# Layer 0 attention of a two-layer AdaLN kernel: score products by pairs of head groups, four probability buffers, contexts two steps behind

## Chip, cores and metric

One core of a Trainium2 chip. The metric is the device time of one execution in microseconds; lower is better. All times below are from one profiled execution, or from timed runs where that is said.

## What is computed

Two transformer layers over x of shape 8 x 256 x 256 (batch, tokens, channels), each with adaptive layer norm, attention, and a feed-forward part; layer 1's feed-forward is a mixture of 16 experts (6 per token) with a shared expert. The change concerns layer 0's attention alone:

```python
q = rope((x @ Wq).reshape(B, T, 32, 8)); k = rope((x @ Wk).reshape(B, T, 8, 8)); v = x @ Wv   # 8 key/value heads
k, v = repeat(k, 4), repeat(v, 4)                     # 4 query heads share one key/value head
scores = where(causal, -inf, einsum("bhtd,bhsd->bhts", q, k))
attn = softmax(scores / sqrt(8)); ctx = einsum("bhts,bhsd->bthd", attn, v); out = ctx @ Wo
```

T is 256 and a head has 8 channels, so one batch row has 8 groups g (one key/value head and its 4 query heads) and scores of 256 x 256 for each of 32 heads.

## The kernel before, in words

Five engines run programs of their own, written out by hand: TensorE (`pe`), VectorE (`dve`), ScalarE (`act`), GpSimd (`po`, POOL in the profile) and SyncE (`sp`, DMA issue). They meet only by semaphores; `wait(eng, sem, b, per, n)` (L139) waits until turn b has raised the semaphore n times. There is no planner: the order of the lines in each engine's program is the order of its work.

Layer 0 runs in 8 turns (`layer0_turns`, L443), one for each batch row `ia`. A turn computes the attention of row `ia`, and beside it the feed-forward part of row `jf = ia - 1`, layer 1's attention of row `c1 = ia - 2` and layer 1's norm and routing of row `c2 = ia - 3`. The pieces of these other rows are placed between the steps of the attention by small tables (`PE0_MAX`, `PE0_CTX`, `DVE0`, `DVE0_CTX`, `ACT0_CTX`, `POOL0_CTX`, L463 to L468): `gu` and `down` are the large products of the feed-forward part, `tanh`, `high`, `tile` its steps on ScalarE, VectorE and POOL (hidden tiles 0 to 7).

A turn has two stages. In the first the maxima of the scores are found (`scores(n)` on TensorE, L1810, with four row groups of 24 rows in four banks; `maxima(n)` on VectorE, L1230). In the second, which the change touches, the scores are made again in transposed form, keys on partitions, with the maximum already taken off by two additional rows. For each group g, in step g of a loop over 8:

- TensorE writes SPA (PSUM banks 0 and 1, 1024 columns) with two products of 512 columns (L1902: keys 0 to 127 against query heads 0, 1 and then 2, 3), and SPB (bank 2, 512 columns) with one (L1907: keys 128 to 255 against the later half of the queries of all four heads). All three read rows 32*(g%4) and following of the stacked operands `KST` and `QST`, 26 rows.
- ScalarE takes the exponential of SPA (L944) and of SPB (L949) into the probability buffer `PR[g % 2]`, [128, 6*256].
- POOL sets the part above the diagonal to zero in each of the two (`affine_select`, L717, semaphore `masked`).
- TensorE multiplies with the values (`pv`, L1881 to L1891: eight products into bank 4, `CTX`), and VectorE copies the context out (L1311, semaphore `o_done`).

On TensorE `pv(g - 1)` stands behind the scores of step g, so one step behind. After the loop come the transposes of the next row's input (`xnT`, L1931), `ctx_back(0)` and `(1)` (transposes of contexts 0 to 3, L1941), `pv(7)`, layer 1's context (L1717), the last `gu`, `ctx_back(2)` and `(3)`. Layer 1's attention of row `c1` is spread over the same loop: `xnT` at step 2, keys and values at 3, its transpose at 4, scores at 5 (L1704), maximum and exponentials (L1471, L861), normalisation by VectorE (L1478, two instructions), transposes of its probabilities at step 7 (L1711). On POOL two indirect DMAs (`send`, L687) that scatter token rows to the experts stand behind the masks of steps 4, 5 and 7. On VectorE, ahead of the loop, stand the fifth hidden tile, a residual, `mean` of layer 1 and the routing parts (`route`, `route2`); POOL waits for that mean at step 0 (`norm(1, "attn", c1)`).

`SETUP` is an area of the start of the kernel ([128, 12160]), whose columns from 8192 on are free once the weights are prepared.

Of the kernel before, what the change touches and what calls it, by code (L numbers as in the profile page):

```python
# [25 lines left out]
P = 128  # L26
NB = 8
# [16 lines left out]
LATE_AT = 10  # L44
WIDE = 2 * INNER
# [145 lines left out]
def adaln_two_layers(nc, x, consts, routeb, routef, padrows, cT, wmod, wq, wk, wv, wo, w13, w2, wk1, wv1, bcol1, wo1,  # L191
                     bo1, gate, moe, gate_rows, hs, xs, acc, out):
    ctx = ExitStack()
    with ctx:
# [141 lines left out]
        PR = [s0("probs0", [P, 6 * T]), s0("probs1", [P, 6 * T])]  # L336

        MODR = PR[0][0:NB, :]
        GR = PR[1][0:NB, 0:2 * D].rearrange("b (s d) -> b s d", s=2)
        GT = PR[1][0:NB, 2 * D:4 * D].rearrange("b (s d) -> b s d", s=2)  # L340
# [299 lines left out]
        def _(po):  # L640
# [49 lines left out]
            def turn0(ia, jf, nxt):  # L690
# [19 lines left out]
                tile(3)  # L710
                for g in range(KV):

                    pa = PR[g % 2][:, 0:4 * T].rearrange("p (r t) -> p r t", r=REP)[:, :, 0:P]
                    pb = PR[g % 2][:, 4 * T:6 * T].rearrange("p (r t) -> p r t", r=REP)
                    for n, pr in enumerate((pa, pb)):
                        wait(po, s["exp_done"], ia, 2 * KV, 2 * g + n + 1)
                        po.affine_select(out=pr, in_=pr, compare_op=ALU.is_ge, fill=0.0, base=0,  # L717
                                         pattern=[[0, REP], [1, P]], channel_multiplier=-1).then_inc(s["masked"], 1)
# [47 lines left out]
        def _(act):  # L766
# [116 lines left out]
            def turn0(ia, jf, nxt):  # L883
# [57 lines left out]
                for g in range(KV):  # L941
                    wait(act, s["pv_ps"], b, KV, g - 1)
                    wait(act, s["st_ps"], b, 2 * KV, 2 * g + 1)
                    nc.scalar.activation(PR[g % 2][:, 0:4 * T], SPA, ACT.Exp, scale=SC0).then_inc(s["exp_done"], 1)  # L944
# [4 lines left out]
                    nc.scalar.activation(PR[g % 2][:, 4 * T:6 * T], SPB, ACT.Exp, scale=SC0).then_inc(s["exp_done"], 1)  # L949
# [114 lines left out]
        def _(dve):  # L1064
# [153 lines left out]
            def turn0(ia, jf, nxt):  # L1218
# [87 lines left out]
                for g in range(KV):  # L1306
                    if g == KV - 1:
                        contexts(0)
                        contexts(1)
                    wait(dve, s["pv_ps"], b, KV, g + 1)  # L1310
                    dve.tensor_copy(OS[:, g, :], CTX[:, 0:T]).then_inc(s["o_done"], 1)  # L1311
                    if g == 0:
# [12 lines left out]
                    if g == 5:  # L1325
                        part("softmax", c1)
                contexts(2)
# [237 lines left out]
        def _(pe):  # L1565
# [190 lines left out]
            def turn0(ia, jf, nxt):  # L1756
# [124 lines left out]
                def pv(g):  # L1881
                    wait(pe, s["masked"], b, 2 * KV, 2 * g + 2)
                    wait(pe, s["o_done"], b, KV, g)
                    o, pr = CTX[:, 0:T], PR[g % 2]
# [8 lines left out]

                for g in range(KV):
                    c, R = g // 4, slice(32 * (g % 4), 32 * (g % 4) + 3 * DH + 2)
# [255 lines left out]
```

## Time and profile before

| | |
|---|---|
| median of 3 timed runs | 1130.54 us (1122.22 to 1133.53) |
| the profiled execution | 1124.66 us |
| its span, first to last instruction | 1122.9 us |
| mean granted TensorE clock | 0.881 of full speed |

The table of rows below is read so: an engine's row has its start in us from the start of the span, the time it took, engine, line, operation, output and inputs, shape and count of the instructions merged in it; in brackets stands the time the engine stood idle before it and what released it. Matmuls are pipelined: the time that one row adds to TensorE is better read from one row's start to the next one's.

### The profile page before, as it was taken

What the parts mean: (1) busy time and instruction counts of PE and PEld (TensorE: products, weight loads), DVE (VectorE), ACT (ScalarE), POOL (GpSimd) and SP (SyncE); (2) the same over time, 40 slices, a digit from 0 to 9 for tenths busy, and PEclk for the clock granted to TensorE, in tenths of its full rate; (3) what the DMA queues carried; (4) which work ended last, traced back from release to release, by engine and by line L of the source; (5) the groups of instructions that cost most, each with busy time, mean ns of one, the idle gap of its engine ahead of it and who ended that gap; (6) DMA issues with size and microseconds to landing.
All of it is one profiled execution on the core that took longest, in us unless ns stands there. A gap on an engine that the chain in (4) does not pass through costs nothing. (4 is left out here: it accounts for less than half of the span.)

```text
span 1122.9 us, 21170 instructions
## 1 busy us (share of the span) xinstructions
PE 942.5 (84%) x6577; PEld 749.7 (67%) x6577; DVE 710.4 (63%) x2200; ACT 460.0 (41%) x1120; POOL 455.9 (41%) x479
## 2 busy tenths in 40 slices
PE   1579969899899889889889988686969999999960
PEld 0435746658658657657657668586968999999950
DVE  0671645746736756757748745488838777777747
ACT  0314324263343352353352434254527555555530
POOL 0133014150351561451352444453217676666750
PEclk9866979989869789789789898698979999999985
DMA  9981752705500010100100101652266777777768
GB/s 365 315 262 47 228 165 86 259 12 188 174 23 17 35 52 6 53 32 11 48 33 16 43 32 59 223 208 90 91 195 124 128 125 128 126 129 127 127 102 263
DMA packets 73049, 133.33 MB, mean 119 GB/s; under 512 B 8144, under 2 KB 63312, under 8 KB 71520
## 3 DMA queue, kind: packets, MB, share of 16 engines
q0 software_dynamic: 20736, 28.85, 14.8%
q1 hardware_dynamic: 42528, 50.69, 14.5%
q10 hardware_dynamic: 9680, 52.45, 13.8%
q8 instruction: 59, 0.97, 0.4%
q14 instruction: 46, 0.38, 0.1%
HBM read 96.27 MB, written 77.64 MB: 155 GB/s over the span
## 5 line engine op out<-in xcount | busy, mean ns | idle before, releaser
L761 POOL DMA_INDIRECT ffn_sums<-tile_y,tile_index x112 | 176.4, 1575 | 116.6 <-ACT tile_y L1003 52.0
L1982 PE MATMUL psum<-moe_weights,hT_ffn_high 128*128 (+1 forms) x576 | 135.8, 359 | 14.6 <-DVE hT_ffn_low L1532 14.6
L1237 DVE TENSOR_REDUCE minus_max<-psum 128x2 f32<-128x512 f32 (+1 forms) x192 | 119.1, 683 | 36.1 <-PE psum L1834 28.8
L658 POOL TENSOR_TENSOR hid_low<-hid,hid_high 128x256 fp32r<-128x256 f32 x64 | 46.8, 731 | 197.8 <-ACT hid_high L814 197.8
L687 POOL DMA_INDIRECT expert_rows<-token_rows,places x96 | 99.4, 1036 | 49.8 <-DVE places L1420 25.5
L717 POOL TENSOR_SCALAR_AFFINE_SELECT probs<-probs 128x512 f32<-128x512 f32 x128 | 82.0, 654 | 91.9 <-ACT probs L944 68.6
L1982 PEld LDWEIGHTS psum<-moe_weights,hT_ffn_high 128*128 128x128 f32 x576 | 94.6, 197 | 20.6 <-issue 11.8
L1982 PE MATMUL psum<-moe_weights,hid_high 88*128 (+1 forms) x576 | 106.2, 307 | 0.0
L944 ACT ACTIVATE probs<-psum 128x1024 f32<-128x1024 f32 x64 | 65.6, 1025 | 80.0 <-PE psum L1902 79.9
L1311 DVE COPY ctx_raw<-psum 128x256 f32<-128x256 f32 x64 | 27.1, 423 | 110.5 <-PE psum L1889 110.2
L980 ACT ACTIVATE hid<-psum 128x176 f32<-128x176 f32 x144 | 45.8, 318 | 93.4 <-PE psum L1982 93.1
L1982 PEld LDWEIGHTS psum<-moe_weights,hid_high 88*128 88x128 f32 x576 | 79.8, 196 | 0.6 <-issue 0.5
L1902 PE MATMUL psum<-q_stack,k_stack 26*128 26x512 f32 x128 | 55.5, 518 | 29.0 <-DVE minus_max L1237 14.5
L1532 DVE TENSOR_TENSOR hT_ffn_low<-psum,hT_ffn_high 128x256 fp32r<-128x256 f32 x128 | 54.2, 423 | 39.6 <-ACT hT_ffn_high L1011 39.4
L1343 DVE SCALAR_TENSOR_TENSOR hid<-hid,psum 128x176 f32<-128x176 f32 x144 | 48.3, 335 | 46.9 <-ACT hid L980 46.5
L1982 PE MATMUL psum<-moe_weights,hT_ffn_low 128*128 (+1 forms) x288 | 71.5, 330 | 0.0
L1587 PE MATMUL psum<-hT_ffn_high,w_high 128*128 128x256 f32 x256 | 62.1, 328 | 5.0 <-ACT hT_ffn_high L801 2.7
L2041 PE MATMUL psum<-ident,tile_rows 128*128 128x128 f32 x256 | 52.9, 289 | 14.5 <-DMA tile_rows<-expert_rows 9.2
L988 ACT ACTIVATE hid_high<-psum 88x256 fp32r<-88x256 f32 x144 | 54.8, 381 | 12.3 <-PE psum L2013 11.8
L1003 ACT ACTIVATE tile_y<-psum 128x256 f32<-128x256 f32 x112 | 43.1, 385 | 38.0 <-PE psum L1982 38.0
L1982 PE MATMUL psum<-moe_weights,hid_low 88*128 (+1 forms) x288 | 58.6, 286 | 0.0
L1011 ACT ACTIVATE hT_ffn_high<-psum 128x256 fp32r<-128x256 f32 x128 | 48.7, 381 | 23.6 <-PE psum L2041 13.4
(264 smaller groups left out, 2263.9 us busy)
## 6 DMA issues: line engine op xcount, KB each, us to landing
expert_rows<-in_padrows ACTq DMA_DIRECT2D x8, 4608.0 KB, 24.8
tile_rows<-expert_rows SPq DMA_DIRECT2D x112, 144.0 KB
acc_rows<-ffn_sums SPq DMA_DIRECT2D x24, 256.0 KB, 6.3
ffn_sums<-in_padrows ACTq DMA_DIRECT2D x2, 2048.0 KB, 36.1
moe_raw<-in_moe ACTq DMA_DIRECT2D x3, 1216.0 KB, 11.9
moe_raw<-in_moe ACTq DMA_DIRECT2D x2, 1824.0 KB, 14.0
setup_area<-in_wmod SPq DMA_DIRECT2D x2, 1536.0 KB, 12.8
moe_raw<-in_moe ACTq DMA_DIRECT2D x1, 2432.0 KB, 26.0
```

What stands on the lines that cost most here:

```text
L687: po.indirect_dma_start(xs[:, :], bass.IndirectOffsetOnAxis(ap=IDX[par][:, tt, k:k + 1], axis=0), HR[:, par, tt, :], None).then_inc(sent[p ...
L717: po.affine_select(out=pr, in_=pr, compare_op=ALU.is_ge, fill=0.0, base=0, pattern=[[0, REP], [1, P]], channel_multiplier=-1).then_inc(s[" ...
L761: po.indirect_dma_start(acc[i % SUMS][:, :], bass.IndirectOffsetOnAxis(ap=IX[:, i:i + 1], axis=0), YS[:, i % 4, :], None, compute_op=ALU.a ...
L944: nc.scalar.activation(PR[g % 2][:, 0:4 * T], SPA, ACT.Exp, scale=SC0).then_inc(s["exp_done"], 1)
L988: nc.scalar.activation(HH[q % 3][0:HK, :], BK[h_bank(q)][0:HK, 0:T], ACT.Copy, scale=0.5 if q < NSH else 1.0).then_inc(s["high"], 1)
L1011: nc.scalar.activation(HFH[:, u % 2, :], BK[a_bank(u)][:, 0:D], ACT.Copy).then_inc(s["x_high"], 1)
L1237: dve.tensor_reduce(to, B_MAX[gg].rearrange("p (r t) -> p r t", r=REP if u == 0 else 2), AX.X, ALU.max, negate=True).then_inc(s["max_done" ...
L1532: dve.tensor_tensor(HFL[:, u % 2, :], BK[a_bank(u)][:, 0:D], HFH[:, u % 2, :].bitcast(F32), ALU.subtract)\
L1587: ins = mm(out, w[wi], m[mi], start=first, stop=last)
L1902: ins = mm(SPA[:, i * 512:(i + 1) * 512], KST[R, c, 0:P], QST[R, c, 2 * i:2 * i + 2, :], start=True, stop=True)
L1982: ins = mm(out, x(k, xs_), w(k, ws), start=(first and n == 0), stop=(last and n == 5), skip_group_check=True)
L2041: ins = nc.tensor.transpose(BK[a_bank(u)][:, k * P:(k + 1) * P], XT[:, u % 4, k * P:(k + 1) * P], ident)
```

## The change

- The two products that fill SPA come from two neighbouring groups (a pair, `first` and `first + 1`) in place of one. In an even step they are query heads 0, 1 of both groups (chunk 0), in an odd step the later halves of keys and queries (chunk 2) of both. SPB holds heads 2, 3 of group g (chunk 1). Each of the three products keeps its size.
- There are four probability buffers: the two of before as one tensor, and two in `SETUP` from column 8192. One exponential writes the same columns of the two buffers of a pair.
- POOL masks one part in an even step and three in an odd one.
- `pv(g - 2)` stands in step g; `pv(6)` comes behind the loop and the transposes of the next row's input, and VectorE's copies move with it (`keep`).
- On VectorE the order ahead of the loop is now `route`, fifth hidden tile, `route2`, residual, `mean`.

```diff
+PROBS_AT = 8192
-        PR = [s0("probs0", [P, 6 * T]), s0("probs1", [P, 6 * T])]
+        PRP = [s0("probs", [P, 2, 6 * T])[:, :, :],
+               SETUP[:, PROBS_AT:PROBS_AT + 2 * 6 * T].rearrange("p (n c) -> p n c", n=2)]
+        PR = [PRP[g // 2 % 2][:, g % 2, :] for g in range(4)]
...
                 for g in range(KV):
-                    for n, pr in enumerate((pa, pb)):
-                        wait(po, s["exp_done"], ia, 2 * KV, 2 * g + n + 1)
-                        po.affine_select(out=pr, in_=pr, ...)
+                    if g % 2 == 0:
+                        causal(g, 0, 2 * g + 2)
+                    else:
+                        causal(g - 1, 1, 2 * g + 1)
+                        causal(g, 1, 2 * g + 1)
+                        causal(g, 0, 2 * g + 2)
...
-                    wait(act, s["pv_ps"], b, KV, g - 1)
+                    if g % 2 == 0:
+                        wait(act, s["pv_ps"], b, KV, 2 * pair - 2)
                     wait(act, s["st_ps"], b, 2 * KV, 2 * g + 1)
-                    nc.scalar.activation(PR[g % 2][:, 0:4 * T], SPA, ACT.Exp, scale=SC0).then_inc(s["exp_done"], 1)
+                    lo = 0 if g % 2 == 0 else 4 * T
+                    nc.scalar.activation(PRP[pair % 2][:, :, lo:lo + 512], SPA.rearrange("p (n c) -> p n c", n=2), ACT.Exp,
+                                         scale=SC0).then_inc(s["exp_done"], 1)
...
+                part("route", c2)
                 tile(4)
+                part("route2", c2)
                 if prev is not None:
                     residual0(prev, 1)
                 part("mean", c1)
-                part("route", c2)
-                part("route2", c2)
...
-                for g in range(KV):
-                    if g == KV - 1:
-                        contexts(0)
-                        contexts(1)
+                def keep(g):
                     wait(dve, s["pv_ps"], b, KV, g + 1)
                     dve.tensor_copy(OS[:, g, :], CTX[:, 0:T]).then_inc(s["o_done"], 1)
+                for g in range(KV - 1):
+                    if g > 0:
+                        keep(g - 1)
...
+                keep(KV - 2)
+                contexts(0)
+                contexts(1)
+                keep(KV - 1)
...
-                    for i in range(2):
-                        ins = mm(SPA[:, i * 512:(i + 1) * 512], KST[R, c, 0:P], QST[R, c, 2 * i:2 * i + 2, :],
-                                 start=True, stop=True)
-                    ins.then_inc(s["st_ps"], 1)
+                    st(SPA[:, 0:512], first, 0 if g % 2 == 0 else 2)
+                    st(SPA[:, 512:1024], first + 1, 0 if g % 2 == 0 else 2).then_inc(s["st_ps"], 1)
                     parts(PE0_CTX, g)
                     wait(pe, s["exp_done"], b, 2 * KV, 2 * g)
-                    mm(SPB, KST[R, c, P:T], QST[R, c, :, P:T], start=True, stop=True).then_inc(s["st_ps"], 1)
+                    st(SPB, g, 1).then_inc(s["st_ps"], 1)
-                    if g:
-                        pv(g - 1)
+                    if g > 1:
+                        pv(g - 2)
...
                     xnT(0, "attn", nxt, B_XNT)
+                pv(KV - 2)
```

## Rows read from the trace of the kernel before

**Rows 1.** The page, part 1: busy us, share of the span, instructions of each engine

```profile
PE 942.5 (84%) x6577; PEld 749.7 (67%) x6577; DVE 710.4 (63%) x2200; ACT 460.0 (41%) x1120; POOL 455.9 (41%) x479
```

**Rows 2.** Windows: us, busy of each engine, granted clock, DMA share, GB/s

```profile
88.00:98.00 10.00, 10.00 (x73) 4.70 (x70) 2.18 (x7) 5.44 (x8) 4.84 (x9) 0.50 0.01 3
...
176.00:186.00 10.00, 9.25 (x100) 6.09 (x101) 5.56 (x19) 6.04 (x11) 4.92 (x8) 1.00 0.01 2
...
384.00:386.00 2.00, 0.37 (x4) 0.13 (x2) 2.00 (x4) 0.60 (x1) 0.00 (x0) 0.80 0.00 0
386.10:396.00 9.90, 9.75 (x44) 6.20 (x44) 6.11 (x31) 4.47 (x9) 4.03 (x7) 0.53 0.16 56
396.30:411.30 15.00, 15.00 (x120) 9.62 (x121) 6.78 (x21) 9.19 (x16) 8.65 (x14) 1.00 0.03 11
411.30:416.50 5.20, 3.03 (x29) 1.27 (x32) 4.18 (x7) 3.94 (x8) 4.71 (x8) 0.94 0.27 90
416.70:423.30 6.60, 5.74 (x46) 4.23 (x37) 3.31 (x14) 1.62 (x3) 2.93 (x4) 0.54 0.12 45
```

**Rows 3.** Timeline, TensorE: scores of a step in turn 0 and in turn 4

```profile
89.29 1.22 PE L1902 MATMUL psum<-q_stack,k_stack 26*128 26x512 f32 x2
90.31 0.62 PE L1907 MATMUL psum<-q_stack,k_stack 26*128 26x512 f32 x1
...
408.05 0.72 PE L1902 MATMUL psum<-q_stack,k_stack 26*128 26x512 f32 x2
408.61 0.39 PE L1907 MATMUL psum<-q_stack,k_stack 26*128 26x512 f32 x1
408.93 0.64 PE L1886 MATMUL psum<-probs,v_aug 128*32 128x256 f32 x8
```

**Rows 4.** Timeline, TensorE: products of four row groups in the stage of the maxima

```profile
450.58 0.51 PE L1837 MATMUL psum<-k_stack,q_stack 24*128 24x256 f32 x8
```

**Rows 5.** Timeline, TensorE: the end of turn 4's second stage

```profile
409.72 1.13 PE L1704 MATMUL psum<-attn 128*128 128x256 f32 x4
...
412.11 0.64 PE L1886 MATMUL psum<-probs,v_aug 128*32 128x256 f32 x8 [0.37 <-POOL probs L717]
...
414.11 0.73 PE L1902 MATMUL psum<-q_stack,k_stack 26*128 26x512 f32 x2 [1.14 <-ACT probs L944]
...
415.76 0.99 PE L1886 MATMUL psum<-probs,v_aug 128*32 128x256 f32 x8 [0.66 <-POOL probs L717]
...
418.03 1.12 PE L1711 MATMUL psum<-ident,xn 128*128 128x128 f32 x4 [0.86 <-DVE xn L1478]
...
422.94 1.13 PE L1717 MATMUL psum<-hT,attn 128*128 128x256 f32 x4
```

**Rows 6.** Timeline, ScalarE, VectorE and POOL in the same stretch

```profile
413.04 1.02 ACT L944 ACTIVATE probs<-psum 128x1024 f32<-128x1024 f32 x1
...
413.38 0.78 DVE L1099 TENSOR_SCALAR xn_attn<-residual,mv0a,rstd0a 128x256 f32<-128x256 f32 x2
...
414.26 3.72 DVE L1478 TENSOR_SCALAR xn<-xn,softmax 128x256 f32<-128x256 f32 x2
...
413.51 0.96 POOL L687 DMA_INDIRECT expert_rows<-token_rows,places  x1 [0.30 <-issue]
414.49 1.22 POOL L717 TENSOR_SCALAR_AFFINE_SELECT probs<-probs 128x512 f32<-128x512 f32 x2
```

**Rows 7.** Timeline, VectorE and TensorE ahead of and in step 2 of turn 4

```profile
389.20 0.42 DVE L1212 SCALAR_TENSOR_TENSOR hid<-hid,psum 128x256 f32<-128x256 f32 x1 [2.56 <-ACT hid L807]
...
398.95 0.66 PE L1574 MATMUL psum<-ident,xn 128*128 128x128 f32 x4
```

**Rows 8.** Waits from 100 to 600 us: us in total, times, longest

```profile
PE psum L1886 <- POOL probs L717: 5.5, 11, 0.9
...
PE psum L1902 <- ACT probs L944: 5.4, 6, 1.3
...
PE psum L1711 <- DVE xn L1478: 3.4, 3, 1.3
```

More of the change, by code:

```diff
@@ L335, in adaln_two_layers @@
         NMT = s0("minus_max_T", [32, 2, T], F32)
-        PR = [s0("probs0", [P, 6 * T]), s0("probs1", [P, 6 * T])]
-        MODR = PR[0][0:NB, :]
-        GR = PR[1][0:NB, 0:2 * D].rearrange("b (s d) -> b s d", s=2)
-        GT = PR[1][0:NB, 2 * D:4 * D].rearrange("b (s d) -> b s d", s=2)
+        PRP = [s0("probs", [P, 2, 6 * T])[:, :, :],
+               SETUP[:, PROBS_AT:PROBS_AT + 2 * 6 * T].rearrange("p (n c) -> p n c", n=2)]
+        PR = [PRP[g // 2 % 2][:, g % 2, :] for g in range(4)]
+        MODR = PRP[0][0:NB, 0, :]
+        GR = PRP[0][0:NB, 1, 0:2 * D].rearrange("b (s d) -> b s d", s=2)
+        GT = PRP[0][0:NB, 1, 2 * D:4 * D].rearrange("b (s d) -> b s d", s=2)
         OS = s0("ctx_raw", [P, KV, T])
@@ L710, in turn0, with causal @@
                 tile(3)
-                for g in range(KV):
-                    pa = PR[g % 2][:, 0:4 * T].rearrange("p (r t) -> p r t", r=REP)[:, :, 0:P]
-                    pb = PR[g % 2][:, 4 * T:6 * T].rearrange("p (r t) -> p r t", r=REP)
-                    for n, pr in enumerate((pa, pb)):
-                        wait(po, s["exp_done"], ia, 2 * KV, 2 * g + n + 1)
-                        po.affine_select(out=pr, in_=pr, compare_op=ALU.is_ge, fill=0.0, base=0,
-                                         pattern=[[0, REP], [1, P]], channel_multiplier=-1).then_inc(s["masked"], 1)
+                def causal(g, part, count):
+                    pr = PR[g % 4][:, 0:4 * T].rearrange("p (r t) -> p r t", r=REP)[:, :, 0:P] if part == 0 else \
+                        PR[g % 4][:, 4 * T:6 * T].rearrange("p (r t) -> p r t", r=REP)
+                    wait(po, s["exp_done"], ia, 2 * KV, count)
+                    po.affine_select(out=pr, in_=pr, compare_op=ALU.is_ge, fill=0.0, base=0,
+                                     pattern=[[0, REP], [1, P]], channel_multiplier=-1).then_inc(s["masked"], 1)
+                for g in range(KV):
+                    if g % 2 == 0:
[4 more added lines that the diff above has]
+                        causal(g, 0, 2 * g + 2)
                     if g == 0 and c1 is not None:
@@ L941, in turn0 @@
                 for g in range(KV):
-                    wait(act, s["pv_ps"], b, KV, g - 1)
+                    pair = g // 2
+                    if g % 2 == 0:
+                        wait(act, s["pv_ps"], b, KV, 2 * pair - 2)
                     wait(act, s["st_ps"], b, 2 * KV, 2 * g + 1)
-                    nc.scalar.activation(PR[g % 2][:, 0:4 * T], SPA, ACT.Exp, scale=SC0).then_inc(s["exp_done"], 1)
+                    lo = 0 if g % 2 == 0 else 4 * T
+                    nc.scalar.activation(PRP[pair % 2][:, :, lo:lo + 512], SPA.rearrange("p (n c) -> p n c", n=2), ACT.Exp,
+                                         scale=SC0).then_inc(s["exp_done"], 1)
                     if g == 0:
@@ L948, in turn0 @@
                     wait(act, s["st_ps"], b, 2 * KV, 2 * g + 2)
-                    nc.scalar.activation(PR[g % 2][:, 4 * T:6 * T], SPB, ACT.Exp, scale=SC0).then_inc(s["exp_done"], 1)
+                    nc.scalar.activation(PR[g % 4][:, 2 * T:4 * T], SPB, ACT.Exp, scale=SC0).then_inc(s["exp_done"], 1)
                     if g == 0:
@@ L1883, in pv @@
                     wait(pe, s["o_done"], b, KV, g)
-                    o, pr = CTX[:, 0:T], PR[g % 2]
+                    o, pr = CTX[:, 0:T], PR[g % 4]
                     for r in range(REP):
@@ L1891, in pv, with st @@
                     ins.then_inc(s["pv_ps"], 1)
+                def st(out, g, chunk):
+                    c, R = g // 4, slice(32 * (g % 4), 32 * (g % 4) + 3 * DH + 2)
+                    if chunk < 2:
+                        ins = mm(out, KST[R, c, 0:P], QST[R, c, 2 * chunk:2 * chunk + 2, :], start=True, stop=True)
+                    else:
+                        ins = mm(out, KST[R, c, P:T], QST[R, c, :, P:T], start=True, stop=True)
+                    return ins
                 for g in range(KV):
-                    c, R = g // 4, slice(32 * (g % 4), 32 * (g % 4) + 3 * DH + 2)
+                    c, first = g // 4, g // 2 * 2
                     if g == 0:
```

## Prediction

> **What bounds the kernel now.** I read the page first, for the share of each engine: TensorE is busy 84% of the span, VectorE, the next, 63% [rows 1]. That is an average, so next came the view of windows, laid over one turn of layer 0 (turn 4 of turns 0 to 7; turns 5 and 6 look the same). Its stage of scores, probabilities and contexts runs from 386 to 424 us, and the windows show three different limits in it [rows 2]. After a wait (0.37 us busy of 2.00 from 384 to 386) TensorE is busy from 386.1 to 396 for 9.75 of 9.90 us at a mean granted clock of 0.53, so nearly all of it at 1.2 GHz. From 396.3 to 411.3 it is busy 15.00 of 15.00 at 1.00 (2.4 GHz): TensorE itself is the limit. From 411.3 to 416.5 it is busy 3.03 of 5.20: here it waits. From 416.7 to 423.3 the clock is back at 0.54, which follows the waiting. The timeline of that tail says for whom TensorE waits: 0.37 us for a POOL mask, 1.14 for an exponential, 0.66 for a mask, 0.86 for the VectorE normalisation of layer 1's probabilities [rows 5]. The view of waits gives the totals from 100 to 600 us: 5.5 us for masks, 5.4 for exponentials, 3.4 for the normalisation [rows 8].
>
> **The array: pairs in two row groups.** No instruction is added or removed: three score products of 512 columns per head group, two exponentials, two masks. What changes is that the two products of one SPA fill read different 32-row groups and write banks 0 and 1. Today both use one row group, and the pair takes 1.02 us from start to start of the next at 1.2 GHz (89.29 to 90.31) and 0.56 at 2.4 GHz (408.05 to 408.61) [rows 3]. What products of four row groups do is shown in the stage of the maxima: eight products of 256 columns, 2048 columns, take 0.51 us from first start to last end, against 0.72 for the pair with its 1024 [rows 3, 4]. They overlap, with the same type and nearly as many rows (24 against 26). So I take half of a pair's time, less some 0.04 for the second start: 0.46 us saved cold, 0.24 warm. The bounds are nothing (no overlap; the order is no worse than now, so not below nothing) and 0.51 and 0.28. There are 64 pairs. By the timeline 19 start cold (5 in turn 0, 2, 1 and 3 in turns 1 to 3, 2 in each later turn) and 45 warm; of the warm ones I count the last two of turns 2 to 7 at nothing, because there the next exponential, not TensorE, is late [rows 5]. 19 x 0.46 + 33 x 0.24 = 16.7 us. The cover is real: from 386 to 411 TensorE has no idle time to absorb it, and ScalarE, next in the loop, needs 1.02 us for the wide exponential [rows 6] and some 0.6 for the one half as wide, where a step of turn 4 takes 2 us and more.
>
> **The tail: contexts two steps behind.** Call T the end of layer 1's scores (409.72 + 1.13 = 410.85). ScalarE's order is unchanged there: layer 1's exponentials, then the one for group 6 at 413.04, done at T+3.2; score 7 starts at T+3.26 (414.11) before and after [rows 5, 6]. Context 5, which waited for its mask, is now context 4 and has long had it, so TensorE runs out of work at about T+1.4 and stands 1.9 us: the removed mask wait does not vanish, it merges with the wait for ScalarE. After score 7 the order is context 5 (0.79 us by 408.93 to 409.72 [rows 3, 5]), layer 1's transposes, the next turn's transposes, context 6, eight transposes, context 7, layer 1's context. Context 5 starts about T+4.05 (its SPB product waits for the exponential done at T+3.7), so layer 1's transposes can start at T+4.85 if VectorE is ready. Today they start at T+7.2, for the two normalisations take 3.72 us together, beside POOL's masks [rows 5, 6].
>
> On the port the trace shows this much: the same form of instruction on VectorE, just before, beside POOL's indirect DMA, takes 0.78 us for two; beside the masks 3.72 [rows 6]. The Trainium skill, "SBUF — State Buffer", section "Who interferes with whom", says why: VectorE's tensor_scalar in its two-port mode and GpSimd share one port pair, and whoever comes second is blocked for the other's whole instruction. By it the normalisation is cheap only where no mask runs; the trace agrees in these two rows.
>
> Afterwards VectorE copies context 4, ready since T+1.4, instead of context 5, so the normalisation starts near T+2.8, while POOL is in the two sends of step 5 (T+2.0 to T+4.35, with three masks now in front of them), and should be done at T+3.7. Then transposes to T+5.95, context 6 after its mask (exponential done T+4.8, POOL then has one mask, a low part and the mask: T+6.35) to T+7.2, transposes to T+8.2, context 7 to T+9.0, layer 1's context to T+10.0. Before, it ended at 422.94 + 1.13 = T+13.2 [rows 5]. So 3.2 us if the clock stays at 2.4 GHz. If it falls again, 5.8 us of this work takes about 1.8 times as long (1.02 to 0.56 in rows 3), half of it under the mask waits: 0.9 us are left. I take 2.0, between the two, because an idle stretch of 1.9 us remains. Turns 3 to 7: 10 us. Turns 1 and 2 have mask waits of some 1.4 us together (5.5 less 1.03 in each of turns 3 to 6 [rows 5, 8]); I take 1.0.
>
> **What is moved.** On VectorE the first routing part goes ahead of the fifth hidden tile, where VectorE stands idle 2.56 us [rows 7], so it costs nothing; but residual and mean of layer 1 now come after the second part, about 1.8 us later. POOL's rstd is queued behind that mean, and the masks of step 1 behind the rstd: the first of them at about 395.8, where context 0 is wanted at 396.7. The placing, and with it layer 1's transposes on TensorE (398.95 now [rows 7]), would be ready at about 397.5, just when TensorE arrives. I charge 0.1 us in five turns. If this cover is gone (1 us late) it costs 1 us a turn, 5 in all. POOL's masks come as one and three instead of two and two; their number and 0.61 us each [rows 6] stay. The four buffers cost no instruction, and the wait of ScalarE for a buffer is met by a context three steps old. No DMA is moved; sends stay at their steps.
>
> **Sum.** 16.7 + 10 + 1.0 - 0.5 = 27 us. The stages after layer 0 follow by the same chain, so all of it should reach the end. The profiled execution took 1124.66 us (span 1122.9, 1.8 around it): 1097.7. The median of the runs shown, 1130.54, lies 5.9 above it; I take about half of that on top: **1100 us**.
>
> **Rivals.**
> 1. *The tail gives nothing back* (chance 0.20). For it: the idle time gathers in one place before score 7, and every fall of the clock in turn 4 follows a stretch of waiting [rows 2]. If the normalisation still falls beside the masks, its 2.9 us more shift the tail by 1.5 us in four turns. Against: three of the four waits are gone from the tail, and from 176 to 186, with scores, contexts and twelve transposes, the clock stayed at 1.00 [rows 2]. Time: only the array's 16.7, less up to 6: 11 to 17 us, about 1113.
> 2. *The pair does not overlap* (0.10). For it: no row shows two products of 512 columns in two row groups. Against: rows 4. Only the tail's 10.5 us remain: about 1116.
> 3. *The clock takes it all: slower* (0.07). With shorter pairs TensorE could be granted 1.2 GHz through 396 to 411 as well. For it: from 88 to 98 it was busy 10.00 of 10.00 with little but these scores and contexts and was granted 0.50 [rows 2]. Against: from 176 to 186 the same mix kept 1.00, and the large products of the feed-forward part stay in their places. The same 15 us at about 1.8 times the duration cost 12 us a turn, 72 in turns 2 to 7, less 27: some 1172. It decides from 27/6 = 4.5 us lost a turn, that is when some 5.6 of these 15 us go cold.
>
> **How the numbers follow.** The forecast has 0.55 (own range 1090 to 1108). The remaining 0.08 is more than forecast: full overlap, the whole tail warm and a shorter cold stretch at its start, 36 us and more, below 1090. The range of 8 in 10 reaches from 1086 (full bounds of both terms) to 1121 (rival 2 with the cover of the moved parts gone). A measurement of this kernel tells about 1% from no change, so faster means below 1119: the forecast, rivals 1 and 2 for the most part, and the remainder, cut for what I may have missed, 0.80; within 1%, 0.13; slower, rival 3, 0.07.
>
> **What would show it.** Right: the pair of score products in 0.3 us warm and 0.55 cold, start to next start; no wait of contexts for masks in steps 2 to 6; the two normalisations in 0.8 us instead of 3.7; layer 1's context ending at T+10 to T+12; a turn 4 us shorter. Wrong: pairs as long as now (rival 2), a window after 411 still at 0.54 for 6 us (rival 1), or the windows before 411 below 1.00 (rival 3); waits of contexts or of layer 1's transposes for VectorE's placing would make the moved parts the new limit.

## The result and the profile after

| | before | after |
|---|---|---|
| median of 20 timed runs each | 1130.4 us (1122.2 to 1134.6) | 1128.1 us (1106.7 to 1131.1) |
| ratio after / before, 95% interval | | 0.9887 [0.9855, 0.9919] |
| the profiled execution, its span | 1124.66, 1122.9 us | 1128.8, 1127.0 us |
| mean granted TensorE clock | 0.881 | 0.869 |

By the ratio the change makes the kernel 1.1% faster; the forecast of 1100 us meant 2.7%. The twenty runs of after lie in two groups, 7 from 1106.7 to 1121.0 us and 13 from 1125.7 to 1131.1; the ratio, like every ratio below, is formed with a kernel's runs within 1.5% of its shortest, here the first group, and the profile below is of the second, so ratios are compared with ratios, and the profile is read for its order of events. By the medians of all runs the gain is 0.2%. Part 1 of the page answers to [rows 1]: TensorE's busy time is what it was (942.5 before).

```profile
PE 943.0 (84%) x6577; PEld 750.1 (67%) x6577; DVE 702.0 (62%) x2200; ACT 457.9 (41%) x1120; POOL 452.7 (40%) x479
```

The score pairs became shorter and the busy time did not, so the first question is at which clock TensorE worked. Windows over the second stage of turn 4, as in [rows 2] (us, busy of PE, PEld, DVE, ACT, POOL, granted clock, DMA share, GB/s):

```profile
378.00:380.00 2.00, 0.27 (x3) 0.04 (x1) 2.00 (x4) 0.60 (x1) 0.00 (x0) 1.00 0.00 0
380.20:382.30 2.10, 2.10 (x13) 1.24 (x13) 1.46 (x12) 1.54 (x4) 0.14 (x1) 0.97 0.00 0
382.50:385.60 3.10, 3.10 (x14) 2.66 (x14) 2.86 (x14) 1.61 (x3) 1.03 (x2) 0.51 0.03 11
386.00:388.00 2.00, 2.00 (x15) 1.32 (x14) 0.88 (x4) 1.73 (x4) 0.91 (x2) 1.00 0.25 74
389.10:399.70 10.60, 9.88 (x54) 6.08 (x43) 3.84 (x14) 2.93 (x5) 5.58 (x10) 0.52 0.02 8
400.00:406.60 6.60, 6.43 (x59) 3.94 (x57) 2.35 (x6) 4.53 (x9) 3.29 (x5) 1.00 0.07 28
406.70:409.20 2.50, 0.85 (x16) 0.41 (x16) 2.09 (x7) 1.92 (x6) 2.07 (x3) 1.00 0.09 31
409.50:416.50 7.00, 7.00 (x50) 4.30 (x49) 0.94 (x3) 3.33 (x6) 5.76 (x8) 0.52 0.21 76
```

Before, the stage had two stretches at about 1.2 GHz: one at its start and one in the tail. Now it has three: a short one (3.1 us), a new one of 10.6 us in its middle, and the tail's as before. The timeline of TensorE says what stood before each (columns as in [rows 3]):

```profile
388.69 0.85 PE L1906 MATMUL psum<-probs,v_aug 128*32 128x256 f32 x8 [0.49 <-POOL probs L719]
...
390.69 1.11 PE L1594 MATMUL psum<-ident,xn 128*128 128x128 f32 x4 [0.72 <-DVE places L1440]
391.73 0.79 PE L1920 MATMUL psum<-q_stack,k_stack 26*128 26x512 f32 x2
392.45 0.58 PE L1666 MATMUL psum<-w_hadamard_high,hid_high 128*128 128x256 f32 x1
...
403.19 0.50 PE L1920 MATMUL psum<-q_stack,k_stack 26*128 26x512 f32 x2
403.53 0.39 PE L1918 MATMUL psum<-q_stack,k_stack 26*128 26x512 f32 x1
...
404.64 1.13 PE L1724 MATMUL psum<-attn 128*128 128x256 f32 x4
...
409.27 0.64 PE L1920 MATMUL psum<-q_stack,k_stack 26*128 26x512 f32 x2 [1.72 <-ACT setup_area L958]
...
417.55 1.13 PE L1737 MATMUL psum<-hT,attn 128*128 128x256 f32 x4
```

The pair of score products (L1918 in an even step, L1920 in an odd one) takes 0.34 us from start to next start at 2.4 GHz (403.19 to 403.53) where it took 0.56, and 0.72 at 1.2 GHz (391.73 to 392.45). There the next row is a large product and not the third score product, so the 1.02 of [rows 3] is not its counterpart; that is the 1.14 us of e3 below, where the same row follows. Two waits are new, both in step 2: 0.49 us for a mask and 0.72 for the placing. The clock falls between them, some 0.3 us after the first has ended (388.69), so the second lies inside the 10.6 us at 1.2 GHz:

```profile
388.70:388.90 0.20, 0.20 (x4) 0.15 (x8) 0.20 (x2) 0.15 (x1) 0.20 (x1) 1.00 0.67 236
...
389.10:389.90 0.80, 0.80 (x15) 0.21 (x4) 0.77 (x3) 0.00 (x0) 0.80 (x3) 0.50 0.30 104
```

The tail waits 0.26 us for context 4's mask and then 1.72 in one place, before score 7, and the 7.0 us at 1.2 GHz follow that; layer 1's context ends at 418.68. With T = 405.77 (404.64 + 1.13) this is T+12.9; it was T+13.2.

VectorE, POOL and ScalarE in the same turn show who was late:

```profile
386.77 0.15 DVE L1103 BATCH_NORM_AGGREGATE mv1a<-bn1a 128x2 f32<-128x6 f32 x1
388.13 1.30 DVE L1114 TENSOR_SCALAR xn<-residual,mv1a,rstd1a 128x256 f32<-128x256 f32 x2 [1.21 <-issue]
390.28 0.35 DVE L1440 TENSOR_SCALAR places<-r_places 128x16 int32<-128x16 f32 x1
...
408.79 0.62 DVE L1498 TENSOR_SCALAR xn<-xn,softmax 128x256 f32<-128x256 f32 x2
```

```profile
387.00 0.23 POOL L654 TENSOR_SCALAR ve1a<-mv1a 128x2 f32<-128x2 f32 x1 [3.44 <-DVE mv1a L1103]
387.31 0.72 POOL L655 TENSOR_TENSOR rstd1a<-ve1a,minus_half 128x2 f32<-128x2 f32 x1
388.01 1.90 POOL L719 TENSOR_SCALAR_AFFINE_SELECT probs<-probs 128x512 f32<-128x512 f32 x3
...
407.97 0.98 POOL L690 DMA_INDIRECT expert_rows<-token_rows,places  x1 [0.17 <-issue]
409.25 0.99 POOL L690 DMA_INDIRECT expert_rows<-token_rows,places  x1 [0.30 <-issue]
```

The mean is done at 386.92. POOL had stood for it 3.44 us, with three masks queued behind its rstd; TensorE wants the first of them for context 0. VectorE's own next step, layer 1's input, waits for the rstd and then runs 1.30 us beside the masks, and the placing is done at 390.63. So in this turn one late mean holds both things for which TensorE waits in step 2; e1 below shows how much of the placing's lateness that is. The two normalisations of the tail (L1498) take 0.62 us instead of 3.72 [rows 6]: they now run beside POOL's indirect DMAs (L690) and not beside masks. The rule of the Trainium skill that the prediction cites (page "SBUF — State Buffer", section "Who interferes with whom") has VectorE blocked while GpSimd holds the shared port pair for an instruction; these rows agree in that no mask runs and nothing is slow, and that an indirect DMA beside them does not block them is what the rows show.

The view of waits from 100 to 600 us, as [rows 8]:

```profile
PE psum L1920 <- ACT setup_area L958: 8.4, 5, 1.7
...
PE psum L1594 <- DVE places L1440: 3.2, 4, 0.9
PE psum L1906 <- POOL probs L719: 3.2, 8, 0.6
```

In total the waits for masks fell from 5.5 to 3.2 us and those for the normalisation are gone; those for exponentials grew from 5.4 to 8.4, and 3.2 for the placing are new.

Where the time went is best seen turn by turn, from the first score row of each turn to that of the next (turn 7: to the end of layer 1's context):

| turn | 0 | 1 | 2 | 3 | 4 | 5 | 6 | 7 |
|---|---|---|---|---|---|---|---|---|
| before | 73.1 | 66.5 | 77.6 | 85.2 | 81.2 | 81.7 | 80.2 | 34.3 |
| after | 69.9 | 64.3 | 79.4 | 82.1 | 81.8 | 81.9 | 81.9 | 38.1 |
| e1_mean_first | 70.2 | 64.4 | 76.2 | 77.3 | 76.2 | 77.3 | 76.2 | 35.1 |
| e3_one_row_group | 73.1 | 71.8 | 79.0 | 77.5 | 86.3 | 82.0 | 77.3 | 42.6 |
| e4_fill_tail | 69.3 | 65.5 | 73.6 | 79.3 | 77.6 | 79.1 | 78.8 | 35.8 |
| e13_mean_fill_tail | 69.5 | 65.5 | 73.5 | 79.3 | 74.9 | 74.8 | 78.8 | 33.0 |

Turns 0 and 1, in which no row of layer 1 is carried along, became 3.2 and 2.2 us shorter. In e3, an experiment below that has all of the change but the overlap of the pair, turn 0 takes before's 73.1 us. From turn 2 on nothing is left of it but in turn 3. What comes after turn 7's context is code that the change doesn't touch; it takes 459.2 us before, 463.1 after, and between 460.7 and 465.2 in the experiments, so some 5 us between two profiled executions mean nothing.

### The profile page after: what moved, and what is told of

It reads as the page before. It is cut to its first block and busy times, and to the rows that moved or that the text cites. A ratio compares the mean times of both kernels' runs of the same rounds, so it can differ in the third digit from the quotient of the medians.

```text
span 1127.0 us, 21143 instructions
## 1 busy us (share of the span) xinstructions
PE 943.0 (84%) x6577; PEld 750.1 (67%) x6577; DVE 702.0 (62%) x2200; ACT 457.9 (41%) x1120; POOL 452.7 (40%) x479
## 3 DMA queue, kind: packets, MB, share of 16 engines
q0 software_dynamic: 20736, 28.85, 14.6%
q10 hardware_dynamic: 9680, 52.45, 13.4%
## 5 line engine op out<-in xcount | busy, mean ns | idle before, releaser
L1252 DVE TENSOR_REDUCE minus_max<-psum 128x2 f32<-128x512 f32 (+1 forms) x192 | 119.1, 682 | 35.8 <-PE psum L1854 28.6
L690 POOL DMA_INDIRECT expert_rows<-token_rows,places x96 | 99.1, 1033 | 49.7 <-DVE places L1440 25.3
L1552 DVE TENSOR_TENSOR hT_ffn_low<-psum,hT_ffn_high 128x256 fp32r<-128x256 f32 x128 | 54.1, 423 | 38.1 <-ACT hT_ffn_high L1026 37.9
L1918 PE MATMUL psum<-q_stack,k_stack 26*128 26x512 f32 x128 | 50.3, 557 | 22.7 <-DVE minus_max L1252 14.5
L719 POOL TENSOR_SCALAR_AFFINE_SELECT probs<-probs 128x512 f32<-128x512 f32 x64 | 40.0, 646 | 67.9 <-ACT probs L964 59.2
L1026 ACT ACTIVATE hT_ffn_high<-psum 128x256 fp32r<-128x256 f32 x128 | 48.7, 381 | 21.9 <-PE psum L2069 11.7
L1849 PE MATMUL psum<-mask_bf,ident_bf 128*128 128x256 bf16 (+1 forms) x192 | 45.8, 321 | 14.1 <-DVE minus_max L1252 12.5
```

Of the source, the lines that this page charges most:

```text
L690: po.indirect_dma_start(xs[:, :], bass.IndirectOffsetOnAxis(ap=IDX[par][:, tt, k:k + 1], axis=0), HR[:, par, tt, :], None).then_inc(sent[p ...
L1026: nc.scalar.activation(HFH[:, u % 2, :], BK[a_bank(u)][:, 0:D], ACT.Copy).then_inc(s["x_high"], 1)
L1252: dve.tensor_reduce(to, B_MAX[gg].rearrange("p (r t) -> p r t", r=REP if u == 0 else 2), AX.X, ALU.max, negate=True).then_inc(s["max_done" ...
L1552: dve.tensor_tensor(HFL[:, u % 2, :], BK[a_bank(u)][:, 0:D], HFH[:, u % 2, :].bitcast(F32), ALU.subtract)\
L1918: ins = mm(out, KST[R, c, 0:P], QST[R, c, 2 * chunk:2 * chunk + 2, :], start=True, stop=True)
```

## The experiments

The theories were: A, what the pairs save is lost again to waits of TensorE in step 2 and in the tail and to the 1.2 GHz that follows them; B, the waits of step 2 alone are the loss; C, the pairs save nothing. Ratios are to the kernel before.

**The mean earlier (e1).**

```diff
                 tile(4)
-                part("route2", c2)
                 if prev is not None:
                     residual0(prev, 1)
                 part("mean", c1)
+                part("route2", c2)
```

> The changed kernel, with residual and mean of layer 1 moved ahead of the second routing part on VectorE again. Theory A (the clock takes the gain: TensorE now stands 0.49 us before context 0 and 0.72 us before layer 1's transposes in step 2 of turns 3 to 7, and 1.72 us before score 7, and is granted 1.2 GHz after each): the two waits of step 2 go, and with them the stretch at 1.2 GHz that begins near 389 us in turn 4; the turn shortens from 81.9 us by 1 to 5 us, the median falls to 1105 to 1122. Theory B (the waits alone, 1.2 us in five turns, are the loss): median 6 us lower, about 1122, clock as now. Theory C (the pairs save nothing): no change, 1128.

Measured: 1107.36 us (1098.5 to 1115.9), ratio 0.9796 [0.9743, 0.9848], an interval clear of after's. In turn 4 the waits of step 2 are gone and the middle of the stage is at 2.4 GHz; the tail's wait is as it was. Timeline, then windows:

```profile
383.62 0.64 PE L1906 MATMUL psum<-probs,v_aug 128*32 128x256 f32 x8
...
384.41 0.66 PE L1594 MATMUL psum<-ident,xn 128*128 128x128 f32 x4
...
399.18 0.50 PE L1920 MATMUL psum<-q_stack,k_stack 26*128 26x512 f32 x2 [1.72 <-ACT setup_area L958]
```

```profile
374.60:380.30 5.70, 5.70 (x21) 3.75 (x21) 4.41 (x23) 3.54 (x6) 2.16 (x4) 0.50 0.02 6
381.00:396.30 15.30, 15.30 (x130) 9.58 (x128) 7.34 (x23) 10.25 (x19) 9.34 (x15) 1.00 0.14 43
```

Turn 6 is like turn 4. In turns 3, 5 and 7 the wait for the mask is gone too, but the one for the placing is left, and it is longer (in turn 5 1.17 us, in after 0.83), with some 3 us at 1.2 GHz after it and not 10. The row and the windows of turn 5:

```profile
460.51 0.66 PE L1594 MATMUL psum<-ident,xn 128*128 128x128 f32 x4 [1.17 <-DVE places L1440]
```

```profile
452.60:455.90 3.30, 3.30 (x15) 2.86 (x14) 2.95 (x11) 1.81 (x4) 1.49 (x4) 0.50 0.04 13
456.00:462.70 6.70, 5.53 (x45) 3.48 (x44) 6.20 (x22) 4.01 (x9) 3.93 (x7) 1.00 0.23 76
462.90:466.10 3.20, 3.20 (x21) 2.06 (x21) 0.42 (x1) 1.10 (x2) 3.18 (x5) 0.50 0.00 0
```

What differs is the start of the stage. In turn 4 TensorE is at 1.2 GHz for at least 5.7 us there (the window above) and comes to layer 1's transposes 10.1 us after the first score; in turn 5 for 3.3 us, and it comes after 8.9. The placing is ready 10.0 us after the first score in turn 5, only 0.5 us earlier than in after's turn 4. So the late mean explains the wait for the mask and some 0.5 us of the placing; the rest is TensorE's early arrival.

By the ratios this one line is worth 0.9% (some 10 us).

**Old order (e12), and the order without the pairs (e8, e9).** e12 is the changed kernel with VectorE's order of the kernel before; e8 is the kernel before with the changed kernel's order, e9 with that of e1.

```diff
-                part("route", c2)
                 tile(4)
-                part("route2", c2)
                 if prev is not None:
                     residual0(prev, 1)
                 part("mean", c1)
+                part("route", c2)
+                part("route2", c2)
```

> The changed kernel with VectorE's order of the kernel before (fifth hidden tile, residual, mean, both routing parts): the move undone by itself. If the move alone made the step-2 waits, they go and the time comes to the 1107 us that the kernel with the mean ahead of the second routing part took, 1102 to 1112. If the pairs and the later contexts bring TensorE to step 2 earlier than the old order serves it, the wait is then for the routing counts (the rank product waits 0.5 to 2.5 us) in place of the placing, and the time is 1115 to 1130 us.

> The kernel before with the changed kernel's order on VectorE alone (first routing part, fifth hidden tile, second routing part, residual, mean). Theory A (the late mean makes TensorE wait in step 2 and the clock falls after it): layer 1's transposes of step 2 wait for the placing as in the changed kernel, and a cold stretch is added: 1130 to 1150 us, not faster than before. Theory B (the order costs nothing; what the changed kernel lost it lost in the tail): within 3 us of before, 1127 to 1133, and no wait in step 2.

> The kernel before with VectorE's order of the fastest variant so far (first routing part, fifth hidden tile, residual, mean, second routing part), nothing else. If the gain of that variant over the changed kernel (about 20 us) is only the end of the harm that the late mean did, this kernel gains nothing on the kernel before: 1125 to 1135 us. If the order is worth something by itself, it comes out at 1105 to 1120.

Measured: e12 1116.35 us (1110.4 to 1118.6), ratio 0.9885 [0.9808, 0.9961], the same as after; e8 1129.11 us, 1.0021 [0.9968, 1.0075]; e9 1127.98 us, 1.0048 [1.0003, 1.0093]. In e12 the rank product waits for the routing counts in step 2; in e8, with the late mean, step 2 has no wait that it did not have before. One row each of their turn 4, e12 first:

```profile
382.85 0.17 PE L1768 MATMUL psum<-r_selected,rank_rows 128*128 128x16 bf16 x1 [0.39 <-DVE r_counts L1416]
```

```profile
389.99 0.66 PE L1574 MATMUL psum<-ident,xn 128*128 128x128 f32 x4
```

So the move on VectorE is neither a gain nor a loss by itself. With unpaired scores, and the clock as it was in e8 and e9, TensorE comes to step 2 later than any of the three orders needs; with pairs and later contexts it comes before the counts (old order: 5.9 us in 4 waits, the longest 2.0) or before the placing (the change's order). The mean between the two routing parts (e1) leaves no wait there for counts or masks, and one for the placing in three turns; that order is worth nothing without the pairs (e9). In e8 the expectation of theory A, that the late mean alone does harm, was wrong.

**One row group (e3) and no pairs (e2).** In e3 the second product reads the row group of the first, so a part of the scores is left out; in e2 scores, exponentials and masks are as before, and of the change only the later contexts, the four buffers and VectorE's new order stay.

```diff
-                    st(SPA[:, 512:1024], first + 1, 0 if g % 2 == 0 else 2).then_inc(s["st_ps"], 1)
+                    st(SPA[:, 512:1024], first, 0 if g % 2 == 0 else 2).then_inc(s["st_ps"], 1)
```

> The changed kernel with the second product of each SPA fill read from the row group of the first: the scores of the odd group are made from the even group's rows in those columns, so part of the scores is left out, all else stays. The pair cannot overlap. The pair takes 0.56 us at 2.4 GHz and 1.02 at 1.2 GHz again, where the changed kernel shows 0.34 and about 0.5. With TensorE's time reaching the end: 12 to 17 us slower than the changed kernel. Theory A: the turn's period is set by where the clock falls as well, so the difference lies anywhere from -6 to 12 us. Theory C: no difference in the pair's time.

```diff
...
-                    st(SPA[:, 0:512], first, 0 if g % 2 == 0 else 2)
-                    st(SPA[:, 512:1024], first + 1, 0 if g % 2 == 0 else 2).then_inc(s["st_ps"], 1)
+                    st(SPA[:, 0:512], g, 0)
+                    st(SPA[:, 512:1024], g, 1).then_inc(s["st_ps"], 1)
...
-                    st(SPB, g, 1).then_inc(s["st_ps"], 1)
+                    st(SPB, g, 2).then_inc(s["st_ps"], 1)
```

> The changed kernel with the scores unpaired: a step again makes all three products of its own group from one row group, masks two and two; four buffers, contexts two steps behind and VectorE's new order stay. If the pairs give what was predicted and TensorE's time reaches the end, this is 17 us slower than the changed kernel, 1140 to 1146. Theory A (the clock decides): within 6 us of it. Theory C (the pairs save nothing): equal to it within 3 us, and the pair of products takes the same time in both traces.

Measured: e3 1140.21 us, ratio 1.0108 [1.0065, 1.0150]; e2 1140.35 us (1121.0 to 1154.8), 1.0011 [0.9961, 1.0060]. Both are slower than after by 1.2 to 2.2% (12 us by the medians): theory C falls, and so does theory A's figure for e2, within 6 us of after. The same pair in e3, at 1.2 GHz, takes 1.14 us to the next start, against 0.72 above, 0.42 more:

```profile
399.43 1.22 PE L1920 MATMUL psum<-q_stack,k_stack 26*128 26x512 f32 x2
400.57 0.58 PE L1666 MATMUL psum<-w_hadamard_high,hid_high 128*128 128x256 f32 x1
```

e2 also says that the later contexts, with VectorE's new order but without the pairs, gain nothing.

**Filling the waits (e4, e5, e7, e13, e6).** Additional products of 128x128x512 into a bank that is overwritten later keep TensorE busy where it waits: 7 before score 7 (e4), and also 8 before score 0 and 6 before the first `down` products (e5). e7 is e5 with the order of e1, e13 is e4 with the order of e1, e6 is the kernel before with the three fills (5 before score 7 there).

```diff
...
+                    if g == KV - 1:
+                        fill(6, 7)
                     wait(pe, s["exp_done"], b, 2 * KV, 2 * g - 1 if g else 0)
```

> The changed kernel with seven additional products of 128x128 by 512 columns on TensorE ahead of score 7 in turns 1 to 7, into a free bank, read by nobody, in the 1.7 us in which it waits for the exponential. Theory A: TensorE keeps 2.4 GHz from 410 to 417 us of turn 4 (now 1.2 GHz), the tail ends near T+10 instead of T+12.9, and turns 3 to 7 shorten by 2 to 3 us each: 10 to 15 us, median 1112 to 1118. Theory B and C: nothing gained, and up to 0.3 us a turn lost where the products overrun: 1128 to 1130.

> The changed kernel with additional products nobody reads in three waits of each turn: six ahead of the first down product (wait for VectorE's residual), eight ahead of score 0 (wait for the maxima), seven ahead of score 7. Theory A: nearly no 1.2 GHz left in turns 2 to 7 but what the waits in step 2 cause; median 1085 to 1105. Theory B: no better than the fill of the tail alone, 1111 to 1120.

> The changed kernel with both: residual and mean ahead of the second routing part, and additional products in all three waits. Theory A: the lowest of all, 1075 to 1095, turns of 72 to 76 us, granted clock in turns 4 to 6 above 0.95. Theory B: about 1105, as with the mean moved alone.

> The changed kernel with the mean ahead of the second routing part and with additional products of 128x128x512 only in the tail's wait before score 7 (7 of them): both disputed losses removed, nothing else added. Theory A (each of the two waits costs through the clock that follows it): the two gains of 20 and 17 us overlap little, 1090 to 1098 us, as fast as the three fills with the early mean (1096). If a warm tail only brings TensorE to step 2 earlier and a wait there takes the gain: 1100 to 1110.

> The kernel before with the same additional products (five ahead of score 7). Theory A: the clock was the larger part of what turns 2 to 7 lose, so the kernel before falls by 20 to 40 us, to 1090 to 1110, and the difference to the changed kernel with the same products shows what the change gives where the clock is held up: 15 to 27 us. Theory B: within 5 us of 1130.

| | median us | ratio, 95% |
|---|---|---|
| e4, tail | 1110.94 | 0.9843 [0.9799, 0.9888] |
| e5, three places | 1103.67 | 0.9787 [0.9729, 0.9845] |
| e7, three places and e1 | 1096.33 | 0.9734 [0.9678, 0.9791] |
| e13, tail and e1 | 1100.38 | 0.9736 [0.9639, 0.9833] |
| e6, before with three | 1140.14 | 1.0126 [1.0055, 1.0197] |

e5's time lies in theory A's range and not in theory B's; e7's is 1.3 us above A's range. In e4 the tail keeps 2.4 GHz (the window), and layer 1's context ends at 408.36, that is 10.2 us after the end of layer 1's scores, where after has 12.9:

```profile
398.80:408.40 9.60, 9.18 (x97) 6.06 (x97) 5.15 (x21) 5.45 (x12) 8.39 (x12) 1.00 0.17 61
```

```profile
397.04 1.13 PE L1724 MATMUL psum<-attn 128*128 128x256 f32 x4
...
399.88 1.89 PE L1883 MATMUL psum<-w_high 128*128 128x512 f32 x7
...
407.23 1.13 PE L1737 MATMUL psum<-hT,attn 128*128 128x256 f32 x4
```

No data arrives earlier in e4 (score 7 still starts 3.5 us after layer 1's scores), so the 2.7 us of this tail are the clock's alone: the trace shows this, and B falls with it, for the tail is a loss of its own. (The ratios alone would not settle it: the intervals of e4 and after overlap.) Over turns 2 to 7 e4's tails are 14.6 us shorter than after's, but the stretches from the first score to the end of layer 1's scores only 1.8 us: in its turns 3, 5 and 6 nothing waits in step 2, and yet the first 19 us and more are at 1.2 GHz. e13, with both cures, gains 1.5% by the ratios, where they gain 0.9 and 0.4% alone, but 28 us by the medians, where they gain 21 and 17; whether they add up stays open. Its time lies in the range (1100 to 1110) foreseen for a wait in step 2 that takes a part of the gain, and not in theory A's. That wait stands in turns 4, 5 and 7, as it does in turns 3, 5 and 7 of e1:

```profile
381.64 0.66 PE L1594 MATMUL psum<-ident,xn 128*128 128x128 f32 x4 [1.16 <-DVE places L1440]
```

But turns 4 and 5 are shorter (74.9 and 74.8 us) than turns 3 and 6 (79.3 and 78.8), where nothing waits in step 2 and TensorE is at 1.2 GHz from the first score on. Turn 3:

```profile
292.40:312.00 19.60, 19.60 (x89) 12.48 (x90) 10.16 (x45) 9.06 (x16) 9.15 (x15) 0.50 0.11 29
```

e6 went against theory A, which had expected a gain on the kernel before too: it became slower. Its timeline shows where: in turn 4 TensorE, at 2.4 GHz from the first score on, comes to the rank product 2.51 us before the counts, 10 us at 1.2 GHz follow, and layer 1's scores end 27.7 us after the first score (24.6 before); the tail still waits for the normalisation.

```profile
388.52 0.17 PE L1748 MATMUL psum<-r_selected,rank_rows 128*128 128x16 bf16 x1 [2.51 <-DVE r_counts L1396]
...
415.08 0.66 PE L1711 MATMUL psum<-ident,xn 128*128 128x128 f32 x4 [1.42 <-DVE xn L1478]
```

e5 has such a wait too, 1.99 us for context 0's mask in turn 4, and its layer 1's scores end 25.3 us after the first score (25.6 in after); what it gains there is in the tail (10.2 us for 12.9):

```profile
378.85 1.08 PE L1915 MATMUL psum<-probs,v_aug 128*32 128x256 f32 x8 [1.99 <-POOL probs L719]
```

Here the higher clock paid where the other engines were ahead, in the tail, and not at the stage's start, where VectorE or POOL was late.

**Moving the tail's wait instead of filling it (e10, e11).** e10 is e1 with layer 1's exponentials behind ScalarE's step 6; e11 is e10 with the two fills outside the tail.

```diff
-                    if g in (2, 3, 4, 5, 7):
-                        part({2: "modulate", 3: "kv", 4: "v", 5: "exp", 7: "probsT"}[g], c1)
+                    if g in (2, 3, 4, 6, 7):
+                        part({2: "modulate", 3: "kv", 4: "v", 6: "exp", 7: "probsT"}[g], c1)
```

> The changed kernel with the mean ahead of the second routing part, and with layer 1's exponentials one step later on ScalarE, behind the exponentials of step 6 instead of step 5. Theory A (the wait of 1.7 us before score 7 sets the tail's clock): that wait shrinks to under 0.8 us, the tail is granted 2.4 GHz for most of its length in turns 3 to 7, and the time is 1088 to 1102 us. Theory R (rival: the tail then waits as long for layer 1's exponentials and normalisation, now later): 1104 to 1112 us, no better than 1107 with the mean alone.

> As the run before, with additional products of 128x128x512 on TensorE in two places where it waits (8 before the first score of the second stage, 6 before the first large product of the second kind). Theory A: with no fill in the tail the tail stays at 2.4 GHz by itself, so it is at least as fast as 1096 us, which the three fills gave with the mean alone: 1080 to 1096. Theory R: the tail is cold as before, 1098 to 1106.

Measured: e10 1123.16 us (1109.5 to 1126.5), ratio 0.9945 [0.9891, 0.9999]; e11 1102.29 us, 0.9807 [0.9728, 0.9886], in theory R's range. Neither theory had e10 right: it is slower than e1. The wait before score 7 is gone, but two others take its place, and in turn 4 the clock falls with the second:

```profile
402.67 0.66 PE L1731 MATMUL psum<-ident,xn 128*128 128x128 f32 x4 [0.48 <-DVE xn L1498]
...
405.22 1.08 PE L1906 MATMUL psum<-setup_area,v_aug 128*32 128x256 f32 x8 [1.46 <-POOL setup_area L719]
```

The mask for context 6 stands on POOL behind two indirect DMAs and others' masks, so the tail is bound twice, by the normalisation behind the later exponentials and by POOL; it ends 11.7 us after layer 1's scores in turn 4 (11.5 in e1). In turn 3 the same wait is not followed by 1.2 GHz, and the tail ends after 10.5 us (12.8 in e1):

```profile
330.43 0.64 PE L1906 MATMUL psum<-setup_area,v_aug 128*32 128x256 f32 x8 [1.67 <-POOL setup_area L719]
```

```profile
328.00:340.00 12.00, 10.34 (x92) 7.85 (x90) 5.61 (x27) 2.49 (x7) 5.47 (x8) 1.00 0.12 40
```

Over turns 2 to 7 e10's tails are 7 us shorter than e1's, so they are not its loss. That is at the start of its turns 2, 3, 5, 6 and 7, where TensorE is busy without a gap and yet at 1.2 GHz for 19.5 us (turn 5):

```profile
454.00:473.50 19.50, 19.50 (x89) 12.39 (x90) 10.12 (x45) 9.06 (x16) 9.15 (x15) 0.50 0.09 30
```

## Why the prediction was wrong in size, and where it was right

1. *The array term: right.* The pair was foretold at 0.3 us warm and came at 0.34; at 1.2 GHz it saves 0.42 us against the same pair in one row group, for 0.46 foretold. Turn 0 has five cold and three warm pairs, 5 x 0.46 + 3 x 0.24 = 3.0 us: 3.2 measured, and none without the overlap (e3). Undoing it costs 1.2 to 2.2% (14 to 25 us) by the ratios, for 16.7 foretold; the clock differs between these runs too, so the 16.7 are not measured by themselves. Rival 2 is out.

2. *What is moved: this step failed.* The prediction charged 0.1 us a turn and allowed 1 us "if this cover is gone". The cover was gone. It had put the placing at 397.5 and TensorE's arrival at the same time, 11.25 us after the stage's first score (386.25). In the new trace the placing is ready 10.5 us after it (390.63 less 380.16), earlier than thought, but TensorE arrives 9.8 us after it, for two parts of the first steps (380.2 to 382.3, 386 to 388) now run at 2.4 GHz. It waits 0.49 us for the mask and 0.72 for the placing. And the wait was charged as a wait alone, but from the first of the two on 10.6 us are at 1.2 GHz. From the first score to the end of layer 1's scores turn 4 takes 25.6 us, before 24.6; in e1, without these waits, 21.4, and the prediction's terms make it 22.0 (24.6, less 0.8 for a context that now comes later, less 2 x 0.46 + 4 x 0.24 for the pairs, plus 0.1; the 0.8 is missing from the prediction's own sum, an error the other way of some 4 us in turns 3 to 7). The one step is off by 3.6 us in turn 4. In e1's turn 5, with as much waiting (1.17 against 1.21 us) and some 3 us at 1.2 GHz after it, the same stretch takes 22.9, so it is the long time at 1.2 GHz, more than the wait, that costs. That the waits bring it on is read from where they stand and from e1; no run fills them, and why it lasts 10 us in one case and 3 in the other stays open. It is not the move by itself, as e8 and e12 show: with either order some part of VectorE's work is behind the faster TensorE.

3. *The tail term: wrong in size.* The account of what TensorE does there was right: idle time merges before score 7 (1.9 us foretold, 1.72 measured), the normalisations take 0.62 us (0.8 foretold), and at 2.4 GHz the tail would end at T+10 (T+10.2 with the fill). But 2.0 us a turn were taken between 3.2 (warm) and 0.9 (cold), and 0.3 came in turn 4, less than even the cold case: that had half of the slowed work hidden under mask waits, and these were gone, so that all 7.0 us from 409.5 to 416.5 ran at 1.2 GHz with nothing to hide them. (Of the 1.4 us of mask waits that the prediction put into turns 1 and 2, before has 0.7 there; the rest is turn 3's.) The trace of before had the sign of it: each fall of the clock in turn 4 came with a wait [rows 2, 5]. Rival 1 (0.20) named this mechanism and its 1113 us; with the lost 3.6 us of point 2 on top, nothing is left in turns 4 to 6.

4. *The sum.* Turns 3 to 7, one by one: from the first score to the end of layer 1's scores 25.7, 25.6, 25.7, 25.7, 25.7 us (before 29.6, 24.6, 24.9, 25.1, 23.6), and from there to the end of layer 1's context 13.1, 12.9, 12.9, 12.9, 12.4 (before 12.2, 13.2, 13.4, 13.4, 10.7). The terms of points 2 and 3 make the first 13 us shorter in the five turns together and the second 10; they came out 0.6 and 1.3 us longer. That is a miss of 25 us against the terms and 21 against the forecast, whose sum lacks the 0.8: most of the 31 us by which the profiled execution (1128.8) misses its forecast (1097.7). e13, with the mean earlier and the tail filled, has the ratio 0.9736, and the forecast was 1100 of 1130.5, 0.973. That the two agree so closely is in part luck: e13 still waits for the placing in turns 4, 5 and 7, and its long stretches at 1.2 GHz in turns 3 and 6 are in no term of the prediction. The order of events was right in the array and in the tail; the two places where the other engines set the pace were mis-sized, since they were compared with TensorE at its old speed.

5. *Rival 3* (the same mix of work goes cold). Its sign, a window before the end of layer 1's scores below 1.00, did appear, and the 10.6 us are more than the 5.6 from which it was to decide; in exchange the stage's start was at 2.4 GHz for longer. The pairs don't force it: e1 keeps 1.00 from 381 to 396.3 with the same mix. But in some turns of e4, e10 and e13 this mix is at 0.50 for 19 us and more from the first score on, busy without a gap, and the kernel before has such a stretch too (turn 3, 303.4 to 323.6, at 0.50). So what sends it there is not the pairs, and is open; its direction, that the clock takes back what the array gives, was worth more than 0.07.

## What to carry to other kernels

When an edit shortens the work of the bounding engine, its helpers are to be checked at its new, earliest arrival (with every stretch at the higher clock), not at the time at which the old trace shows it. A wait of 0.5 to 1.7 us on TensorE should be charged with the stretch at 1.2 GHz that can come with it, which in the tail cost 2.7 us behind a wait of 1.72 (e4); not every wait brings one (e10, turn 3). Where such a wait can't be removed, products without a use can keep the clock, but here that paid in the tail, and not where another engine was late: nearly the same fill gave the changed kernel 1.0% (e5) and cost the old one 1.3% (e6).

The fastest version by its median is e7, 1096.33 us, 0.9734 of the kernel before, with an interval that overlaps e13's, e5's and e1's; e1 is the cheapest step, one line moved, and adds no work.

## What was not expected of the hardware

How long TensorE stays at 1.2 GHz after a wait differs widely for the same work. The wait before the first score (1.85 to 1.88 us for a maximum) is the same in four of these kernels, and the stretch after it in which TensorE is busy with hardly a gap and the granted clock 0.50 to 0.53 is 3.1 us in after, 5.7 in e1, 9.9 in before (all turn 4) and 19.5 in e10 (turn 5). It differs within one kernel too: 5.7 us in e1's turn 4, 3.3 in its turn 5. In after it began only 2.0 us after the wait had ended (382.2). What sets this length was not found; it stays open, and with it some us a turn in either direction that the count of instructions made here does not foretell.
